# Products of zeros in eight waits of TensorE for a layer norm

**Trace summary.** How to read it: one execution, slowest core, us unless ns; L and a number is a source line. 1 busy time by engine, 2 the same in 40 slices (tenths; PEclk the granted TensorE clock), 3 DMA queues, 4 the chain that set the end, 5 groups by cost and what they waited for, 6 DMA issues and landing times.

```text
span 1775.3 us, 17903 instructions
## 1 busy us (share of the span) xinstructions
PE 1431.3 (81%) x5793; PEld 883.4 (50%) x5794; DVE 856.2 (48%) x1785; ACT 580.8 (33%) x1236; POOL 407.3 (23%) x330
## 2 busy tenths in 40 slices
PE   6798882649899997579999985588575979978699
PEld 3344441537676665235555552355244634864244
DVE  2377775653212113267666644775676123661342
ACT  1055441601111101267777631443161200421000
POOL 1377771000000000544445000332000002830000
PEclk9899996759999999789999998799686989998899
DMA  8777776113666442654446001122000345520122
GB/s 296 283 253 250 254 254 246 45 30 127 229 220 205 143 142 89 159 113 91 96 95 158 1 24 44 63 80 97 0 23 14 132 152 194 162 70 24 47 72 89
DMA packets 117799, 225.02 MB, mean 127 GB/s; under 512 B 13392, under 2 KB 56016, under 8 KB 116960
## 3 DMA queue, kind: packets, MB, share of 16 engines
q1 hardware_dynamic: 78192, 117.03, 19.2%
q0 software_dynamic: 29952, 88.30, 18.1%
q10 hardware_dynamic: 9584, 18.79, 3.2%
HBM read 205.79 MB, written 18.28 MB: 126 GB/s over the span
## 4 chain that ended last, share of the span: by engine, by line
PE 59%; DVE 15%; issue 11%; DMA 5%; POOL 5%; ACT 5%; DVEq 0%; POOLq 0%; SPq 0%; ACTq 0%
PE bank L1699 21%; PE bank L1951 8%; PE bank L2232 5%; PE bank L2190 5%; PE bank L1964 4%; POOL edge_rows L597 2%; PE bank L1751 2%; DMA edge_rows<-edge_destination_rows,dstc 2%; PE bank L1985 2%; DVE work L1360 1%; PE bank L1682 1%; PE bank L1799 1%; PE bank L1861 1%; ACT eh L740 1%; POOL big L644 1%
## 5 line engine op out<-in xcount | busy, mean ns | idle before, releaser
L585 POOL TENSOR_TENSOR rstd<-varp,half 128x3 f32<-128x3 f32 x12 | 11.4, 949 | 855.2 <-DVE varp L1014 560.3
L1699 PE MATMUL bank<-wring,hold 128*128 128x512 f32 x384 | 176.6, 606 | 7.5 <-DVE hold L1335 7.5
L1699 PE MATMUL bank<-wring,xT 128*128 128x512 f32 x288 | 131.0, 614 | 3.1 <-ACT xT L681 3.1
L1699 PEld LDWEIGHTS bank<-wring,hold 128*128 128x128 f32 x384 | 73.6, 194 | 89.1 <-issue 74.2
L1682 PE MATMUL bank<-ident,xn 128*128 128x128 f32 x96 | 22.5, 425 | 99.2 <-DVE xn L1017 99.2
L1280 DVE SCALAR_TENSOR_TENSOR big<-bank,b1e,big 128x128 f32<-128x128 f32 (+1 forms) x64 | 24.6, 384 | 154.4 <-ACT big L772 154.4
L723 ACT ACTIVATE leak<-bank 128x512 f32<-128x512 f32 x96 | 52.1, 595 | 139.5 <-PE bank L1852 139.5
L1699 PEld LDWEIGHTS bank<-wring,xT 128*128 128x128 f32 x288 | 56.6, 198 | 75.0 <-issue 70.4
L1861 PE MATMUL bank<-leak,wsel 128*8 128x256 f32 x384 | 89.8, 388 | 0.4 <-DVE logit L1077 0.4
L2232 PE MATMUL bank<-wring,xT 128*128 128x512 f32 x192 | 87.5, 602 | 0.0
L627 POOL DMA_INDIRECT ring<-message_destination_rows,dstc x48 | 82.0, 1709 | 19.3 <-issue 14.3
(11 more groups left out here) (335 smaller groups left out, 3185.9 us busy)
## 6 DMA issues: line engine op xcount, KB each, us to landing
wring<-in_L_ffn_W SPq DMA_DIRECT2D x64, 512.0 KB, 4.8
more<-in_L_ffn_W SPq DMA_DIRECT2D x48, 512.0 KB, 5.5
wring<-in_L_ffn_experts SPq DMA_DIRECT2D x16, 512.0 KB, 4.4
wring<-in_L_gnn_W SPq DMA_DIRECT2D x12, 512.0 KB, 5.1
pair_logits<-leak ACTq DMA_DIRECT2D x3, 1536.0 KB, 15.8
pair_logits_odd<-leak ACTq DMA_DIRECT2D x3, 1536.0 KB, 20.4
big<-pair_logits SPq DMA_DIRECT2D x3, 1536.0 KB, 13.2
edge_rows<-pair_logits_odd SPq DMA_DIRECT2D x3, 1536.0 KB, 16.4
```

Source lines behind the costliest of these rows:

```text
L1699: last = pe.matmul(out, lhs(k), rhs(k), start=(k == 0), stop=(k == n - 1))
```

**Old kernel.**

| what | before |
|---|---|
| time, median of 3 runs | 1783.53 us (1781.39 to 1789.85) |
| time of the profiled execution | 1776.97 us |
| its span | 1775.3 us |
| mean granted TensorE clock | 0.904 of full speed |
| TensorE busy | 1431.3 us, 81% of the span |
| VectorE busy | 856.2 us, 48% |
| ScalarE busy | 580.8 us, 33% |
| GpSimd busy | 407.3 us, 23% |
| idle of TensorE before the transposes of `xn` (line 1682), until VectorE wrote `xn` | 99.2 us |
| chain that ended last, by engine | PE 59%, DVE 15%, issue 11%, DMA 5%, POOL 5%, ACT 5% |

**Reference program.**

```python
def _layernorm(x, axis=-1, eps=1e-05):
    m = jnp.mean(x, axis=axis, keepdims=True)
    v = jnp.var(x, axis=axis, keepdims=True)
    return (x - m) / jnp.sqrt(v + eps)
...
x = x + _L0_gnn_ref(_layernorm(x, axis=-1), edge_index, ...)
x = x + _L0_ffn_ref(_layernorm(x, axis=-1)[None], ...)[0]
x = x + _L1_gnn_ref(_layernorm(x, axis=-1), edge_index, edge_attr_64, ...)
x = x + _L1_ffn_ref(_layernorm(x, axis=-1)[None], ...)[0]
x = x + _L2_gnn_ref(_layernorm(x, axis=-1), edge_index, ...)
x = x + _L2_ffn_ref(_layernorm(x, axis=-1)[None], ...)[0]
x = x + _L3_gnn_ref(_layernorm(x, axis=-1), edge_index, edge_type_4, edge_weight, ...)
x = x + _L3_ffn_ref(_layernorm(x, axis=-1)[None], ...)[0]
```

**Patch.** Before eight of the `turn` calls, TensorE runs a number of products of the 128x128 tile of zeros with `iota`, the 384 column numbers in single precision. Each writes 384 columns of a PSUM bank whose content is not read before it is written anew, waits for no semaphore and signals none. The numbers are 30, 10, 20, 10, 10, 10, 14 and 19, together 123. The waits themselves stay.

```diff
             turns = [0]
 
+            def keep_going(n, at):
+
+                for _ in range(n):
+                    pe.matmul(bank[at][:, 0:NODES], zeros[:, :], iota[:, :], start=True, stop=True)
+
             def turn(src):
...
             weighted(HEADS - 1)
 
 
+            keep_going(30, at=4)
             turn(xn)
             router(0)
...
                         expert0(NODES)
 
 
+            keep_going(10, at=7)
             turn(xn)
             for g in range(6):
...
+            keep_going(20, at=7)
             turn(xn)
 
             def turn_quant(j, u, at):
...
+            keep_going(10, at=4)
             turn(xn)
             values(("ws",), value_g)
...
+            keep_going(10, at=7)
             turn(xn)
             router(1)
...
+            keep_going(10, at=4)
             turn(xn)
             for r in range(4):
...
+            keep_going(14, at=7)
             turn(y)
             for k in range(4):
                 arrived("wf1", k)
...
+            keep_going(19, at=7)
             turn(xn)
             for k in range(KT):
```

**Forecast.** TensorE waits for VectorE's normalised rows, and its clock was expected to fall again before the turns. No cost, and a few tenths of a microsecond per wait, about 1 us in all, gave 1782 us, range 1768 to 1788.

**Outcome.** The edit saved 0.66% of the run time.

Over twelve runs the changed kernel takes 1773.92 us (1770.81 to 1781.64) and the kernel before 1786.89 us (1781.39 to 1793.35): a ratio of 0.9934, with a 95% interval of 0.9915 to 0.9952. The medians differ by 13 us. The mean granted clock of the profiled executions rose from 0.904 to 0.925. The prediction had 1782 us and a range of 1768 to 1788, and called no change the likeliest.

A forecast was written before the change was run, and what follows sets the result against it.

The forecast's parts named there:

- a clock that is partly held: Granted clock kept for part of the eight waits: a time of 1770 us.
- The clock is what can be won in these waits: Clock falls 2.2 us (first wait) and 3.6 us (fourth) after the last product; about 4.6 us recoverable behind the fourth.
- The length of a call: One product of 384 columns at full clock takes 5.32 / 16 = 0.33 us; 30 fill 9.9 us, 10 fill 3.3.
- the clock falls again before the turns: With 12 and 4.8 us left idle, clock falls later in each wait, before the turns or in their first microsecond.
- That a half-filled wait loses the clock: Idle remainders of 12 us (first wait) and 4.8 (fourth) exceed the 2.2 and 3.6 us after which the clock fell.
- No cost of the zeros: In the waits nothing on the path is lengthened: even at half clock 30 calls take about 20 us, 10 take 6.6.
- 4 to 5 us per wait if the clock holds, 1750 us in all: Clock held through all waits: eight stretches each give back some 4 to 5 us, time about 1750 us.
- Slower through a later rise of the clock, 1788 us: Later fall delays the clock's rise; stretches recovering early stay at half speed some microseconds more, 1788 us; slower had chance 0.04.

**Why the prediction was right and wrong.**

The prediction expected 1782 us, about 1 us below the 1783.53 us of the kernel before, in a range of 1768 to 1788, and gave 0.77 to a change within 0.5%. Over twelve runs of each kernel the medians are 1786.89 and 1773.92 us, 13 us apart, at a ratio of 0.9934 (0.9915 to 0.9952). The time lies in the range by luck and not by the working. The forecast rested on a clock that falls in the waits, and the clock held to the end of all eight; the lower end of the range takes in the 1770 us that the prediction gave, as an unlikely case, for a clock that is partly held.

**The main cause.** The products of zeros keep TensorE's granted clock at full speed up to the end of the wait, so that the work behind it starts at 2.4 GHz and not at 1.2. Behind three of the waits the clock rose from 0.57, 0.58 and 0.63 to 1.00 over the next 11 us, and the stretches from those turns to the following ones became 2.1, 4.3 and 3.5 us shorter. With the same number of instructions on 8 columns in place of 384, which leave TensorE idle before the turns for 6 to 11 us, the ratio was 0.9989 (0.9971 to 1.0007), and the clock 0.57, 0.58 and 0.63 again. With zeros in those three waits alone the ratio was 0.9952 (0.9931 to 0.9972), beside 0.9934 for all eight.

**The clock is what can be won in these waits: right.** The prediction read from the profile that the clock fell 2 to 4 us after the last product, and that about 4.6 us could be had back behind the fourth wait, before the value product of the third graph part. The first transposes and products behind it took 12.8 us instead of 16.9 (from 1253.32 to the end of the last value product at 1270.18, and from 1259.56 to 1272.40), 4.0 us less. The Trainium skill, in "TensorE: Matmul & The Clock Gate", section "Part 1: The HAM clock gate", puts it that the default state is throttled and activity releases the throttle; these traces agree, since the waits that were idle ended at half clock, and those filled to within 1.6 to 3.6 us of the turns ended at full clock.

**The length of a call: the step that failed.** The prediction took a row of 5.32 us for sixteen instructions of 384 columns, in the quantised unit's products, and had 0.33 us for one call. A trace counts instructions, and one call in single precision is two: 246 products for 123 calls, 0.66 us for each call. The prediction so had 30 calls filling 9.9 us and 10 filling 3.3; they filled 19.57 and 6.61. Left idle were 2.46 us of 21.86 in the first wait and 1.64 of 8.09 in the fourth, not 12 and 4.8. So the step to "the clock falls again before the turns" fell too: in seven of the eight filled waits less than 2.5 us stayed idle, the clock was full when every turn began, and it stayed so through five of the eight turns. The source could have shown the length: one pass of the loop behind that row calls the product 2 x 4 = 8 times, and the row counts 16. The Trainium skill, in "FP8 and Floating Point Precision", section "TensorE Precision Notes", has true FP32 as four passes through the array; the trace agrees, for 0.66 us at 2.4 GHz is 1584 column times, 4.1 times the 384 columns.

**That a half-filled wait loses the clock: right, and shown.** With half of the calls, so that 4.9 us stayed idle in the fourth wait and 12.1 in the first, the transposes of `xn` took 2.82 us in all seven waits for it and the ratio was 0.9994 (0.9968 to 1.0021). The conclusion of no change followed from a wrong length through a right mechanism.

**No cost of the zeros: right.** The turns began as VectorE wrote the normalised rows, since even the long calls left 1.6 to 3.6 us idle before them. From the end of the last useful product to the turns it was 21.86 us in the first wait and 8.09 in the fourth, as long as before, so TensorE's 77 us more of busy time cost nothing there.

**4 to 5 us per wait if the clock holds, 1750 us in all: too much.** The prediction multiplied the price of one wait by eight. Three waits paid 2.1, 4.3 and 3.5 us up to the next turn. The rest went in four ways:

- Behind the third wait the quantised unit follows. Its stretch takes 141.3 to 141.4 us in every kernel, with the transposes at 1.5 or at 2.8 us. TensorE waits for GpSimd there, 7.61 us before the change and 8.91 after.
- In the first, fifth and last wait 2.2 to 3.6 us stayed idle, and the clock fell during the turn (1.87, 1.77 and 2.29 us for the transposes, between 1.53 and 2.82). The 24 router products behind the first and the fifth took 5.26 us as before. With more zeros, so that 0.3 to 0.5 us stayed idle, the transposes took 1.53 us in all three and the router products 2.82 and 3.23.
- Behind the fourth wait 4.0 us were won by 1272 us and 2.1 were left at the next turn. The clock fell in the sparse attention work behind, before the change as well as after, but after it the half clock reached further into the products: six of them, `bank<-eT,hold`, took 4.02 us where they had taken 3.01.
- Behind the second wait 1.2 us were won up to the turn of a part's own layer norm, which has no zeros before it, and there the clock was lost where it had not been before. The changed kernel has these rows,

```profile
1057.89 2.34 PE L1687 MATMUL bank<-ident,hold 128*128 128x128 f32 x12 [2.23 <-DVE hold L1404]
1060.99 4.94 PE L1704 MATMUL bank<-xT,wring 128*128 128x384 f32 x8 [0.76 <-ACT hold L681]
```

and the kernel before has these:

```profile
1056.02 1.53 PE L1682 MATMUL bank<-ident,hold 128*128 128x128 f32 x12 [2.24 <-DVE hold L1404]
1058.31 2.82 PE L1699 MATMUL bank<-xT,wring 128*128 128x384 f32 x8 [0.77 <-ACT hold L681]
```

The wait is the same 2.2 us, the first eight products take 2.1 us more, and the stretch from the turn behind the second wait to the one behind the third became 3.2 us longer in all. It was also 2.8 us longer with more zeros in every wait, 6.3 us with half the calls, and unchanged with 8 columns or with zeros in three other waits alone. Nothing is added between the second wait's turn and this one. What moved the fall of the clock is not settled. It was lost there in the three profiles that have zeros of 384 columns in the second wait and kept in the three that don't, but with one profile for each kernel that can't tell chance from cause.

**Slower through a later rise of the clock, 1788 us: did not come as a sum, but its mechanism showed.** In the one profile with half the calls, where the clock fell as forecast, it was at half level for the whole 9.5 us behind the second wait's turn (0.50), and before the change it was 0.83 over the same 9.5 us. The next turn came 3.5 us later after it than before the change. In the changed kernel it showed in small: behind the fifth wait the stretch became 1.1 us longer, since its 48 gather products took 13.60 us where they had taken 13.08, and the first six expert products 1.65 where they had taken 0.94. With zeros in three other waits alone and none here the same stretch was 3.4 us longer than before, so such losses come and go by where the idle time happens to fall. In the changed kernel they add up, with the 3.2 us just told, to 4.3 us, and the three held stretches give 9.8.

**What to carry to other kernels.**

Where TensorE waits a known time and dense products follow, work into an unread bank pays if it reaches nearly to the end of the wait: 1.6 to 1.8 us of idle time were harmless here, 2.2 to 3.6 us cost the clock in the turn, and half the filling was worth nothing (ratio 0.9994). Size it by the calls, not by the instructions that a row counts, and in single precision find how many instructions a call becomes before a time is divided by a count. Price each wait by what follows it: the gain is what the next dense stretch takes at half clock, nothing where another engine sets the pace, and part of it is given back if sparse work comes soon after. Don't take the mean granted clock for the gain: with half the calls it rose by 0.01 and the time stayed, since zeros at full clock inside a wait win nothing.

**What the runs showed that I had not expected.**

The border between holding and losing the clock is a matter of where the idle time falls as well as of its length. Before the turn of `hold` with no zeros ahead of it, every kernel is idle for 2.2 us. The one whose zeros have 8 columns in place of 384 kept its clock through the turn (1.53 us), and the one with the most zeros did not (2.40 us) after the same 2.24 us. The Trainium skill says, in "TensorE: Matmul & The Clock Gate", section "Part 1: The HAM clock gate", that the window in which activity is watched is free-running and does not begin anew with a kernel; these rows agree with that, and do not prove it.

TensorE also idles for 2.4 us in the expert products 245 us behind the first turn, with nothing in the profile that ends the idle time, before the change and not after it. The kernel with 8 columns lost this idle time too, without any gain of clock. So up to 2.4 of the 13 us may be no work of the clock; one trace of each kernel leaves that open.

Last, the first turns began at 370.7 to 383.1 us in the profiles, though no kernel here changes what is ahead of the first wait and the zeros don't lengthen it. A single profile's span is therefore no measure of a gain of 10 us: the spans differ by 2.9 us where the medians of twelve runs of each differ by 13.
